# Context key jobs moved from the cross attention into the units of the self attention, norms moved into the attentions' blocks

## The diff under test

- `later` jobs: the 16 context key jobs of a layer leave the cross attention's job list and go to the self attention's `attention` call. Job i gets its two matmuls after step 2i + 1 (with two of the three rotating PSUM banks of the max pairs), its hi and mid parts on ScalarE two and three steps later, its sum, remainder and lo part on GpSimd (the remainder was on VectorE), and its stores on the sync queue two units later, between the row of one unit and that of the next.
- The norm ahead of each attention runs inside the attention's block; `norm_turned` returns the programs of the engines instead of opening a block.
- The cross attention loads the keys of its first two units before the norm; it has 2 jobs instead of 18, and no max pairs among them.
- GpSimd makes the lo part of a job one job behind instead of two.

```diff
+        later_at = {KT * i + 1: NJ + i for i in range(len(later))}
+        high_at = {s + 2: j for s, j in later_at.items()}
+        middle_at = {s + 3: j for s, j in later_at.items()}
...
+            if s in later_at:
+                uses["job", later_at[s]], count = count, count + 2
...
+        keys_first = range(LOADS_AHEAD) if long else ()
...
+                def store(j):
+                    job = jobs[j]
+                    for part, done in enumerate((hi_done, mid_done, lo_done)):
+                        sp.wait_ge(done, j + 1)
+                        for s in range(len(job["parts"])):
+                            if job["parts"][s] == part:
+                                sp.dma_start(job["dst"](s), parts[part][:, j % JB, 0:job["n"]]).then_inc(parts_out[j % JB], 16)
+
+                for u in keys_first:
+                    load_keys(u)
+                norm.sync(sp)
...
                     rows(u)
                     if u + LOADS_AHEAD < UNITS:
                         load(u + LOADS_AHEAD)
+                    if 0 <= u - 2 < len(later):
+                        store(NJ + u - 2)
+                for i in range(max(0, UNITS - 2), len(later)):
+                    store(NJ + i)
...
             @block.tensor
             def _(pe):
+                norm.tensor(pe)
...
+                def later_job(j):
+
+                    job, n = jobs[j], uses["job", j]
+                    wait(pe, max_read, n - MBANKS + 1)
+                    pe.matmul(psum[:, bank(n), 0:job["n"]], job["w"], job["rhs"], start=True, stop=True).then_inc(straight_made, 1)
+                    wait(pe, max_read, n - MBANKS + 2)
+                    pe.matmul(psum[:, bank(n + 1), 0:job["n"]], job["ws"], job["rhs"], start=True, stop=True).then_inc(swapped_made, 1)
...
                     for u, t in pv_steps[s]:
                         product(u, t)
+                    if s in later_at:
+                        later_job(later_at[s])
...
             def _(act):
+                norm.scalar(act)
...
+                    if s in high_at:
+                        high(high_at[s])
+                    if s in middle_at:
+                        middle(middle_at[s])
...
+                def later_job(j):
+                    job, n, use = jobs[j], jobs[j]["n"], uses["job", j]
+                    of = lambda a: a.rearrange("p (b s) -> p b s", s=job["cos"].shape[2])
+                    dve.wait_ge(straight_made, j + 1)
+                    wait(dve, total_made, j - JB + 1)
+                    dve.tensor_tensor(of(mixA[:, j % JB, 0:n]), of(psum[:, bank(use), 0:n]), job["cos"], ALU.mult).then_inc(max_read, 1)
+                    dve.wait_ge(swapped_made, j + 1)
+                    dve.tensor_tensor(of(mixB[:, j % JB, 0:n]), of(psum[:, bank(use + 1), 0:n]), job["sin"], ALU.mult).then_inc(max_read, 1)
...
             @block.gpsimd
             def _(pool):
+                norm.gpsimd(pool)
...
-                    if j >= 2:
-                        last_part(j - 2)
-                for j in range(max(0, NJ - 2), NJ):
-                    last_part(j)
+                    if j >= 1:
+                        last_part(j - 1)
+                last_part(NJ - 1)
+                for j in range(NJ, len(jobs)):
+                    total(j)
+                    if j > NJ:
+                        last_part(j - 1)
+                    remainder(j)
+                if later:
+                    last_part(len(jobs) - 1)
...
-            attention(bufs, S, k_self_d, v_self, o_tok, jobs, vjobs, par, needed=self_jobs)
-            norm_turned(z_sb, modulate=(w("n2"), w("n2b")), project=(o_tok, oTT, w("so"), None))
+            cuts, later = [0, 401, 801, 1201, SC], []
+            for b in range(B):
+                for lo_, hi_ in zip(cuts, cuts[1:]):
+                    later.append(rope_job("ck", ctxT[:, b * SC + lo_:b * SC + hi_], hi_ - lo_, lo_, CTX_PARTS_K,
+                                          lambda s, b=b, keys=slice(lo_, hi_): k_ctx_d[:, slot_rows(s), b, keys]))
+            attention(bufs, S, k_self_d, v_self, o_tok, norm, jobs, vjobs, par, needed=self_jobs, later=later)
+            norm = norm_turned(z_sb, modulate=(w("n2"), w("n2b")), project=(o_tok, oTT, w("so"), None))
...
-                for lo_, hi_ in zip(cuts, cuts[1:]):
-                    jobs.append(rope_job("ck", ctxT[:, b * SC + lo_:b * SC + hi_], hi_ - lo_, lo_, CTX_PARTS_K,
-                                         lambda s, b=b, keys=slice(lo_, hi_): k_ctx_d[:, slot_rows(s), b, keys]))
...
-            attention(bufs, SC, k_ctx_d, v_ctx, o_tok, jobs, vjobs, par, needed=lambda u: NTOK // 512 + 4 * (u // QUADS + 1))
+            attention(bufs, SC, k_ctx_d, v_ctx, o_tok, norm, jobs, vjobs, par, needed=lambda u: u // QUADS // 2 + 1)
```

More of the change, by code:

```diff
@@ L63, in key_tiles, with __init__ @@
     return [(k, min(P, n - k)) for k in range(0, n, P)]
+class Programs:
+    def __init__(self, sync, tensor, scalar, gpsimd, vector, made, last):
+        self.sync, self.tensor, self.scalar, self.gpsimd, self.vector = sync, tensor, scalar, gpsimd, vector
+        self.made, self.last = made, last
 class Unit:
@@ L269, in norm_turned, with sync, tensor @@
         STAGES = 5
+        def sync(sp):
+            for to, frm in loads:
+                sp.dma_start(to, frm).then_inc(loaded, 16)
+            wait(sp, loaded, 16 * len(loads))
+        def tensor(pe):
+            if modulate is not None:
+                w = modulate[0]
+                pe.matmul(psum[:, 6, 0:B], w[:, 0:P], condT[:, :], start=True, stop=True)
+                pe.matmul(psum[:, 6, B:2 * B], w[:, P:2 * P], condT[:, :], start=True, stop=True).then_inc(mod_made, 1)
+            for i in range(B + STAGES):
+                b = i
+                if project is not None and b < B:
+                    wait(pe, turned_out, b - 1)
+                    for q in range(QT):
+                        mm = pe.transpose(psum[:, b % 2, q * P:(q + 1) * P], project[0][:, b, q, :], ident[:, :])
+                    mm.then_inc(turned, 1)
+                b = i - 1
+                if project is not None and 0 <= b < B:
+                    pe.wait_ge(turned_out, b + 1)
+                    wait(pe, proj_read, b - 1)
+                    for q in range(QT):
+                        o = psum[:, 2 + b % 2, q * D:(q + 1) * D]
+                        at = b * S + q * P
+                        mm = pe.matmul(o, project[1][:, at:at + P], project[2], start=True, stop=project[3] is None)
+                        if project[3] is not None:
+                            mm = pe.matmul(o, ones_row[0:1, :], project[3], start=False, stop=True)
+                    mm.then_inc(proj_made, 1)
+                b = i - 3
+                if 0 <= b < B:
+                    pe.wait_ge(norm_done, QT * (b + 1))
+                    wait(pe, affine_done, b - 1)
+                    for q in range(QT):
+                        mm = pe.transpose(psum[:, 4 + b % 2, q * P:(q + 1) * P], xhat[:, QT * b + q, :], ident[:, :])
+                    mm.then_inc(transposed, 1)
@@ new lines, in scalar, with gpsimd @@
+        def scalar(act):
+            if project is not None:
+                for b in range(B):
+                    act.wait_ge(turned, b + 1)
+                    act.activation(project[1][:, b * S:(b + 1) * S], psum[:, b % 2, 0:S], ACT.Copy).then_inc(turned_out, 1)
+        def gpsimd(pool):
+            for b in range(B):
+                own = slice(QT * b, QT * (b + 1))
+                pool.wait_ge(aggr_done, QT * (b + 1))
+                pool.tensor_scalar(rstd[:, own], mv[:, own, 1], EPS, None, ALU.add).then_inc(eps_added, 1)
+                pool.wait_ge(eps_added, b + 1)
+                pool.tensor_tensor(rstd[:, own], rstd[:, own], nhalf[:, own], ALU.pow).then_inc(rstd_done, 1)
@@ new lines, in vector @@
+        def vector(dve):
+            if modulate is not None:
+                wb = modulate[1]
+                dve.wait_ge(mod_made, 1)
+                dve.tensor_scalar(scl[:, :], psum[:, 6, 0:B], wb[:, 0:1], 1.0, ALU.add, ALU.add).then_inc(mod_ready, 1)
+                dve.tensor_scalar(bia[:, :], psum[:, 6, B:2 * B], wb[:, 1:2], None, ALU.add).then_inc(mod_ready, 1)
+                dve.wait_ge(mod_ready, 2)
+            for i in range(B + STAGES):
+                b = i
+                if b < B:
+                    tiles = range(QT * b, QT * (b + 1))
+                    if project is not None:
+                        dve.wait_ge(proj_made, b + 1)
+                        own = slice(QT * b, QT * (b + 1))
+                        dve.tensor_tensor(src[:, own, :], src[:, own, :], psum[:, 2 + b % 2, 0:QT * D].rearrange("p (t d) -> p t d", t=QT),
+                                          ALU.add).then_inc(proj_read, 1)
+                        dve.wait_ge(proj_read, b + 1)
+                    for t in tiles:
+                        dve.bn_stats(stats[:, t, :], src[:, t, :]).then_inc(stat_done, 1)
```

(113 more changed lines are left out.)

## The computation

```python
for l in range(6):                     # D = 128, 16 heads of 8 channels
    h = adaln(z, cond, n1[l])          # layer norm, then scale and shift by batch
    q, k, v = h @ qkv_w[l].T           # 4 x 256 queries, 4 x 256 keys
    z = z + attn(rope(q), rope(k), v, mask) @ so_w[l].T
    h = adaln(z, cond, n2[l])
    q = h @ cq_w[l].T
    k, v = ctx @ ck_w[l].T, ctx @ cv_w[l].T      # ctx: 4 x 1601 x 128, the same in all layers
    z = z + attn(rope(q), rope(k), v, ctx_mask) @ co_w[l].T
    h = adaln(z, cond, n3[l])
    z = z + gelu(h @ f1[l].T + b1[l]) @ f2[l].T + b2[l]
```

## Where the time went without the edit

| | before |
|---|---|
| time, median of 3 runs | 4553.8 us (4538.43 to 4556.23) |
| the profiled execution's own time | 4558.77 us |
| its span | 4557.0 us |
| TensorE (PE) busy | 3659.8 us, 80% |
| VectorE (DVE) busy | 3081.5 us, 68% |
| ScalarE (ACT) busy | 2521.8 us, 55% |
| GpSimd (POOL) busy | 762.1 us, 17% |
| granted TensorE clock, mean | 0.921 |

### Its profile

The page is one execution under the profiler, slowest core; times in us unless marked ns, Lnnn a source line. Parts: engine busy times, 40 slices in busy tenths (PEclk is TensorE's granted clock), DMA queues, the critical chain, the costliest instruction groups (busy, mean ns, idle before and its releaser), DMA issues. The chain is left out here.

```text
span 4557.0 us, 87878 instructions
## 1 busy us (share of the span) xinstructions
PE 3659.8 (80%) x33692; PEld 1702.2 (37%) x33692; DVE 3081.5 (68%) x6261; ACT 2521.8 (55%) x3319; POOL 762.1 (17%) x736
## 2 busy tenths in 40 slices
PE   5999999967966886688866887778866888668879
PEld 2555555533623223332233323332232323332236
DVE  4666666654257994689746994689846895579921
ACT  3555555525243773457733774457834776437733
POOL 2434343330013001210013000130013000130000
PEclk9999999978978997899978998899978999789989
DMA  2000000012023221232123220242223221232201
GB/s 56 1 14 5 10 5 1 1 40 89 27 66 82 51 46 52 64 65 47 30 73 81 48 46 24 67 89 46 38 64 76 48 53 26 67 83 50 46 23 31
DMA packets 208528, 208.57 MB, mean 46 GB/s; under 512 B 29438, under 2 KB 179034, under 8 KB 206938
## 3 DMA queue, kind: packets, MB, share of 16 engines
q1 hardware_dynamic: 208090, 202.69, 18.8%
HBM read 137.55 MB, written 64.18 MB: 44 GB/s over the span
## 5 line engine op out<-in xcount | busy, mean ns | idle before, releaser
L1254 ACT ACTIVATE probs<-psum 128x1024 f32<-128x1024 f32 x1472 | 1496.2, 1026 | 377.0 <-PE psum L1130 359.9
L1269 DVE TENSOR_REDUCE mp<-psum 128x1 f32<-128x400 f32 (+1 forms) x3072 | 1601.1, 570 | 125.4 <-PE psum L1100 124.4
L1143 PE MATMUL psum<-probs,v_ctx 128*9 128x256 f32 (+1 forms) x9984 | 773.9, 383 | 0.0
L1100 PE MATMUL psum<-kst,qst 57*128 57x400 bf16 (+1 forms) x3072 | 523.5, 337 | 294.3 <-DVE mp L1269 232.0
L1130 PE MATMUL psum<-qst,kst 57*128 57x256 bf16 (+1 forms) x5888 | 589.8, 279 | 2.2 <-ACT v_ctx L1223 2.2
L812 DVE TENSOR_REDUCE mp<-psum 128x2 f32<-128x928 f32 (+1 forms) x256 | 287.5, 1123 | 304.9 <-PE psum L631 304.3
L324 POOL TENSOR_SCALAR rstd<-mv 128x2 f32<-128x2 f32 x84 | 19.0, 226 | 2650.9 <-DVE mv L350 2650.4
L1130 PEld LDWEIGHTS psum<-qst,kst 57*128 57x128 bf16 (+1 forms) x5888 | 177.0, 96 | 603.5 <-issue 553.0
L1282 DVE TENSOR_REDUCE nm<-psum 128x2 bf16<-128x512 f32 x448 | 289.9, 693 | 163.2 <-PE psum L1107 152.0
L760 ACT ACTIVATE probs<-psum 128x1024 f32<-128x1024 f32 (+1 forms) x256 | 248.3, 970 | 162.3 <-PE psum L657 156.3
L1100 PEld LDWEIGHTS psum<-kst,qst 57*128 57x128 bf16 x3072 | 150.6, 93 | 497.3 <-DVE mp L1269 341.5
(11 more groups left out here) (199 smaller groups left out, 4661.9 us busy)
## 6 DMA issues: line engine op xcount, KB each, us to landing
kst<-k_ctx_parts SPq DMA_DIRECT2D x192, 200.1 KB
kst<-k_ctx_parts SPq DMA_DIRECT2D x192, 100.1 KB
qst<-q_parts SPq DMA_DIRECT2D x224, 56.0 KB
kst<-k_self_parts SPq DMA_DIRECT2D x192, 56.0 KB
qst<-q_ctx_parts SPq DMA_DIRECT2D x192, 56.0 KB
kst<-k_ctx_parts SPq DMA_DIRECT2D x192, 50.0 KB
l_moe_w<-in_L_w SPq DMA_DIRECT2D x32, 256.0 KB, 2.7
W<-in_layers SPq DMA_DIRECT2D x7, 1155.0 KB
```

What stands on the lines that cost most here:

```text
L1100: mm = pe.matmul(psum[:, bank(n + hh), 0:cut[c + 1] - cut[c]], qst[rows, r, j, qt * P:(qt + 1) * P], kst[rows, r, j, cut[c]:cut[c + 1]], s ...
L1143: mm = pe.matmul(psum[VW * c:VW * c + VC, AB, 0:S], v[0:n, b, t, 4 * quad + c, :], probs[0:n, m % NP, (2 * hh + j) * S:(2 * hh + j + 1) * ...
L1254: act.activation(probs[0:n, s % NP, :], psum[0:n, slot(("step", s)):slot(("step", s)) + 2, :].rearrange("p a n -> p (a n)"), ACT.Exp, scal ...
L1269: dve.tensor_reduce(mp[:, u % 2, 2 * j + qt, hh, c:c + 1], psum[:, bank(n + hh), 0:cut[c + 1] - cut[c]], op=ALU.max, axis=AX.X).then_inc(m ...
```

## Measured

New time over old: 1.0239, so slower.

The changed kernel takes 4659.78 us (median, 4654.82 to 4661.9) beside 4553.91 us of the kernel before: a ratio of 1.0239, with a 95% interval of 1.0222 to 1.0256. It is slower by 106 us. Where two later runs are compared, note that the kernel before took 4549 to 4554 us beside them, so differences of a few us between runs say nothing.

The account below looks back on a forecast made before the run. The self attention's units were taken to be bound by a sync-queue loop through the shift row. Gains of 37 and 2 us against 35 us back left about 4 us a layer, 24 in six: 4530 us, range 4440 to 4615.

Parts of the forecast that it names:

- What the cross attention's start gains: From second norm to the cross attention's first row of maxima: 74 us become about 37, taking 37 us out of a layer.
- the norms in the blocks: Norms ahead of the attentions: folding them into the attentions' blocks takes another 2 us or so out of a layer.
- What the moved jobs need by their work: Self attention with a job in each unit: by busy time a unit needs about 5.2 us, from 3.9.
- a loop of about 6 us a unit: Self attention, sync queue: row, scores, exponential, output parts and store issues make about 6 us; 35 us a layer given back.
- its slow case: Self attention: row lands later behind stores' 100 KB and loads; loop 6.8 us, layer loses about 7; slower overall: chance 0.32.

## Afterwards

### Why the prediction was wrong

The prediction was 4530 us, slightly faster; the kernel came to 4659.8 us, slower by 2.4%.

Point by point:

- What the cross attention's start gains: forecast 37 us a layer and some 2 us for the norms in the blocks. Measured, the stretch from the second norm to the cross attention's first exponential shrank from 95.9 to 59.0 us, and 2.4 us went between gelu and the self jobs: 39.3 us a layer. The sum is right, its parts by some luck: between the last norm output and the first row of maxima only 33 us went (they are 41 us apart, forecast 37), and the folded norms alone, measured with the jobs in their old place, are worth 22 us in six layers, nearly 4 us in each and not 2.
- What the moved jobs need by their work: forecast 5.2 us for a unit of the self attention, from 3.9. With the new stores put one unit further back on the sync queue, and nothing else changed, a unit took 5.20 us, TensorE busy 4.54 us of it. Right.
- What the stores' place on the sync queue costs: the prediction saw that a job's stores stand between the shift row of one unit and that of the next, and made of it a loop of about 6 us a unit, with nothing for the loads that are issued behind the row. This is the step that failed. A unit took 7.1 us on the mean, and the steps of the self attention grew by 53.3 us a layer where 35 were forecast. The loop through the row was even a little less than forecast: with the loads issued one unit earlier and the stores untouched, a unit took 5.4 us and the steps grew by 32.3 us a layer. The other 21.0 us are the late landing of the loads, the term that the sum lacked. 18 us too little in each of six layers is 110 us of the 130 by which the sum was off.

Five loads for the unit three ahead follow the row on the queue, and the max pair right behind the scores on TensorE waits for the last of them. So there are two chains. The row's chain alone makes a unit of 5.4 us; with the loads issued four units ahead, stores untouched, all units took that, and the kernel 4534.4 us. The loads' chain makes most second units 8.8 to 10.2 us. Two things in the traces go into it. In 85 us of the stage TensorE waited 10.6 us for these loads, in five waits. And its instructions took longer: in one long unit three groups of matmuls, in a stretch with a granted clock of 0.50, took 0.61, 0.64 and 1.90 us instead of 0.39, 0.41 and 1.05, and over the whole stage TensorE was busy 84.4 us at a mean granted clock of 0.84, where the same instructions took 73.4 us at 0.95 with the loads issued earlier. The prediction had no term for a lower clock. Why short and long units alternate isn't shown beyond that.

The prediction named late loads only for its slow case of 6.8 us a unit and 4595 us, the right side but still too little: there too it took the loads for something that delays the row's landing, not as a chain of their own. The 100 KB that it gives to the stores there are those of one store; a job has three.

The main cause of the slowdown: on the sync queue, which issues in order, each job's stores wait for parts that aren't made yet (33 us in an 85 us stretch), ahead of the shift row and loads of later units. With the stores one unit further back the same kernel took 4504.8 us, 1.0% faster than before, so their place costs 155 us and turns a gain of 1.0% into a loss of 2.4%. Of it, the loads' late landing is 21 us a layer and the row 5 us.

By the Trainium skill, DMA: Bandwidth & Descriptors, section Anatomy of one DMA, the DMA engines don't wait on semaphores; the wait happens on the issuing sequencer before dispatch. The trace agrees: during the stall at the mid part's store, 3.8 us, the queue issued nothing, and the shift row and the loads behind it went out after it, though they don't need that part.

Two smaller parts went against the sum. The cross attention's steps grew by 2.6 us a layer. These are the 10 us ahead of their first exponential and the 20 us behind it in one layer, first of the kernel before, then of the changed one (busy us of PE, PEld, DVE, ACT and POOL, then the granted clock, the DMA share and GB/s):

```profile
2501.60:2511.60 10.00, 9.32 (x73) 6.77 (x73) 7.36 (x14) 4.55 (x10) 0.00 (x0) 1.00 0.46 84
2511.60:2531.60 20.00, 16.64 (x212) 5.42 (x208) 19.50 (x39) 16.49 (x17) 0.00 (x0) 1.00 0.21 41
2547.30:2557.30 10.00, 4.38 (x24) 1.32 (x24) 8.52 (x18) 0.76 (x3) 0.00 (x0) 0.68 0.47 84
2557.30:2577.30 20.00, 16.97 (x164) 4.90 (x164) 16.65 (x34) 13.88 (x14) 0.00 (x0) 0.73 0.03 5
```

Before the change TensorE came into the steps from 9.32 us of work in 10 us, at a clock of 1.00; in the changed kernel it came from 4.38 us of work at 0.68, and the first 20 us ran at 0.73 (in two other layers 0.91 and 1.00 before, 0.78 in both after). With the stores one unit further back it was the same (4.38 us, then 0.73), and with the jobs back in their old place and the norms folded it was as before (9.32 us, then 1.00). So this loss goes with the jobs having left that stretch. And GpSimd's lo part, one job behind instead of two, cost 1 us a layer ahead of the self attention. The prediction had nothing for either.

### What to carry to other kernels

A store that is put on an in-order queue must be put where its data is surely made, not where its job is; count from the last part made, and look at what stands behind it in that queue, all of it. When a loop through a queue is summed up, every transfer behind the wait has a consumer and so may make a loop of its own; here one more unit of prefetch was worth 125 us and moving the stores 155 us, and both together no more than the latter. When an engine waits more, look at its granted clock too. And when a change has several parts, time them apart: here the norms alone gain 22 us, the order of GpSimd's work, two lines of the program, lost 45 us where the list of jobs was long, and the moved jobs pay only once their stores are placed right (4504.8 us, against 4527.1 us for the norms alone).

### What the runs showed of the hardware

Two chains through one queue didn't settle at a common period: in the changed kernel the units of the self attention mostly alternated, 5.4 and 8.8 us or more, with the row of one unit and the loads of another in turn as what TensorE waited for. A mean over units hides it; the timeline doesn't.

Waits of some 2 us on TensorE went with a lower clock behind them: the granted clock of a stretch of 3 us, which began 1.6 us after such a wait, was 0.50. In the long units, each with one such wait, it was 0.66 to 0.82 on the mean and TensorE was busy 6.1 to 7.6 us; in the short units between them it was 1.00 and TensorE busy 4.6 us. With the stores one unit further back, where TensorE was busy 87% of the time, the clock over four units was 1.00, and the stage's instructions took 72.7 us of TensorE instead of 84.4.

A small transfer landed late in comparison with its record in the queue. By the Trainium skill, Perfetto Trace Analysis, section DMA Instruction — HWDGE, the record covers the issue and not the movement of data. The trace agrees: the shift row's record is 0.52 us long, from 2425.88, and the matmul that needs the row started at 2427.53, 1.65 us after the issue began.
